# Attention, then a routed feed-forward layer: k of the first two batches and a quarter of the last sums on VectorE, loads re-cut, 79 expert blocks

### Which function is being tuned?

```python
q, k, v = heads(x @ q_w.T + q_b), heads(x @ k_w.T + k_b), heads(x @ v_w.T + v_b)
q, k = apply_rope(q), apply_rope(k)
probs = softmax(einsum('bhqd,bhkd->bhqk', q, k) * Dh ** -0.5)
x = layernorm(x + merge(probs @ v) @ out_w.T + out_b)

p = sigmoid(x @ gate_w.T);  p = p / sum(p)
w, idx = top_k(p, 2);       w = w / sum(w)
gate, up = split(x @ gate_up_proj[e])          # for each expert e
y[e] = (silu(gate) * up) @ down_proj[e]
x = layernorm(x + sum over the two experts of w * y[e])
```

### What was edited?

For batches 0 and 1, the k half of turn and split is done by VectorE instead of GpSimd, k's projection goes to `ps_score` without waiting for the shared bank, and its high plane's six stack DMAs are issued by ScalarE. x is held in one ring of four for both q/k and v. The rotation tables are loaded ahead of the other constants. The gate/up weights come in eight pieces, the pad rows in eight pieces in iterations 5 to 12. `NBLK` is 79 instead of 80. In the tail the tiles 3, 7, ..., 31 are summed in place by VectorE, two `scalar_tensor_tensor` each.

```diff
-NBLK += NBLK % 2
+BY_VECTOR = range(GT - 1, TILES, GT)
+BY_TENSOR = [t for t in range(TILES) if t not in BY_VECTOR]
-        WGU_AT = (0, 0, 4, 5)
+        WGU_AT = (0, 0, 0, 0, 4, 5, 6, 7)
+        PADS_AT = range(5, 13)
+        BY_DVE = (0, 1)
+        BY_ACT = (0, 1)
+        def part(b, j):
+            return ps_score[:, b, 0:2].rearrange("p c t -> p (c t)") if b in BY_DVE and j else unit(f"qk{j}")
 # SyncE
-            sp.dma_start(xT_qk[:, 0], xT_c[:, :, 0:S]).then_inc(s_xqk[0], 16)
             sp.dma_start(wqk[:], wqkT.rearrange("(c p) n -> p c n", p=P)).then_inc(s_wqk, 16)
+            sp.dma_start(xT_b[:, 0], xT_c[:, :, 0:S]).then_inc(s_xT[0], 16)
             sp.dma_start(bqk_sb[:], bqk).then_inc(s_wqk, 16)
-            sp.dma_start(cst[:], const).then_inc(s_const, 16)
+            sp.dma_start(cst[:, 0:ROTATION], const[:, 0:ROTATION]).then_inc(s_rot, 16)
+            sp.dma_start(xT_b[:, 1], xT_c[:, :, S:2 * S]).then_inc(s_xT[1], 16)
+            sp.dma_start(cst[:, ROTATION:], const[:, ROTATION:]).then_inc(s_const, 16)
 ...
-                if i == 2:
-                    sp.dma_start(xs_dram[E * CAP:, :], pads[E * P:, :]).then_inc(s_padded, 16)
 ...
-                    for l in range(3):
-                        stack_plane(i - 1, 1, l)
+                    for l in range(1 if i - 1 in BY_ACT else 0, 3):
+                        stack_plane(sp, i - 1, 1, l)
+                for n, at in enumerate(WGU_AT):
 ...
+                if i in PADS_AT:
+                    n = DEAD * P // len(PADS_AT)
+                    a = (i - PADS_AT[0]) * n
+                    sp.dma_start(xs_dram[E * CAP + a:E * CAP + a + n, :], pads[E * P + a:E * P + a + n, :]).then_inc(s_padded, 16)
 # GpSimd
-                if runs(i, 1):
+                if runs(i, 1) and i - 1 not in BY_DVE:
                     split(i - 1, 1)
-                if runs(i, 0):
+                if runs(i, 0) and i not in BY_DVE:
                     turn(i, 1)
 # ScalarE
                             high_plane(i - 1, 1)
+                            if i - 1 in BY_ACT:
+                                stack_plane(act, i - 1, 1, 0)
 # VectorE
-            dve.wait_ge(s_w, 16 * N_W_DMA)
-            dve.wait_ge(s_setup_pool, 4)
             for i in range(ITERATIONS):
+                if i - 1 in BY_DVE:
+                    split(i - 1, 1)
+                if i in BY_DVE:
+                    turn_cos(i, 0)
+                    turn_cos(i, 1)
+                    turn(i, 1)
 ...
+            def add_answer(t, k):
+                g, m = t // GT, t % GT
+                if k == 0:
+                    dve.wait_ge(s_yt[CHUNK_OF[t]], 16)
+                else:
+                    dve.wait_ge(s_z, TOPK * BY_VECTOR.index(t) + k)
+                V_.scalar_tensor_tensor(out=x1[:, t, 0:D], in0=answers[g % 2][:, g // 2, m, (1 - k) * D:(2 - k) * D],
+                                        scalar=w_top[:, k, t:t + 1], in1=x1[:, t, 0:D], op0=ALU.mult,
+                                        op1=ALU.add).then_inc(s_z, 1)
             for t in range(TILES + 1):
 ...
+                if t < TILES and t % GT < TOPK:
+                    add_answer(t // GT * GT + GT - 1, t % GT)
 # TensorE
-                wait_bank(pe, i, name)
+                if not (b in BY_DVE and name == "qk1"):
+                    wait_bank(pe, i, name)
 ...
-            for t in range(TILES):
+            for t in BY_TENSOR:
```

More of the change, by code:

```diff
@@ L43 @@
 _at = 0
-for _name, _n in (("ident", P), ("before", P), ("cos", S), ("sin", 2 * S), ("expert", E),
+for _name, _n in (("cos", S), ("sin", 2 * S), ("ident", P), ("before", P), ("expert", E),
                   ("upto", E * E), ("first", E), ("base", E), ("place", 2), ("lower", 1), ("answer", TILES)):
@@ L48 @@
 NCONST = _at
+ROTATION = 3 * S
 UNITS = [
@@ L110, in build @@
         bo_sb = sb("bo_sb", [P, D])
-        xT_qk = sb("xT_qk", [P, 2, KC, S])
-        xT_v = sb("xT_v", [P, 2, KC, S])
+        xT_b = sb("xT_b", [P, 4, KC, S])
         xn = sb("xn", [P, ST, D])
@@ L198, in build, with summed @@
         sums = [banks[n // 2][:, n % 2 * D:(n % 2 + 1) * D] for n in range(SUMS)]
-        s_const, s_wqk, s_w, s_experts = (sem("const_loaded"), sem("qk_weights_loaded"), sem("weights_loaded"),
-                                          sem("experts_loaded"))
+        def summed(t):
+            return x1[:, t, 0:D] if t in BY_VECTOR else sums[t % SUMS]
+        s_rot, s_const, s_wqk, s_w, s_experts = (sem("rotation_loaded"), sem("const_loaded"), sem("qk_weights_loaded"),
+                                                 sem("weights_loaded"), sem("experts_loaded"))
         s_setup, s_setup_pool = sem("setup_vector"), sem("setup_pool")
-        s_xqk = [sem(f"xT_qk_loaded{u}") for u in range(2)]
-        s_xv = [sem(f"xT_v_loaded{u}") for u in range(2)]
+        s_xT = [sem(f"xT_loaded{u}") for u in range(4)]
         s_xn = sem("xn_loaded")
@@ L239, in build @@
         s_warm = sem("silu_table_loaded")
-        s_diag, s_sum = sem("weight_diagonals"), sem("answers_summed")
+        s_diag, s_sum, s_z = sem("weight_diagonals"), sem("answers_summed"), sem("answer_added_to_x1")
         s_zs, s_zm, s_zv, s_zr, s_zf, s_o = (sem("z_stats"), sem("z_moments"), sem("z_var_eps"), sem("z_rstd"),
@@ L279, in build, with stack_plane @@
         X = AX.X
+        def stack_plane(engine, b, j, l):
+            engine.wait_ge(s_high[j], b + 1)
+            if l:
+                engine.wait_ge(s_rope[j], ROPE * b + 3 + l)
+            for half in range(2):
+                for n in range(3 - l):
+                    at = half * PAIRS + (PAIR_AT[l] + n if j else PAIR_AT[n] + l)
+                    engine.dma_start(stacks[at:QROWS:2 * PAIRS, b % 3, j], planes[:, b % 2, 2 * j + half, l, :]
+                                     ).then_inc(s_stack[b % 3], 16)
+        def part(b, j):
+            return ps_score[:, b, 0:2].rearrange("p c t -> p (c t)") if b in BY_DVE and j else unit(f"qk{j}")
         block = ctx.enter_context(nc.Block())
@@ L292, in _ @@
                 sp.dma_start(dst, src).then_inc(s_w, 16)
[L294 to L303, removed]
-            for i in range(ITERATIONS):
[L306 to L310, removed]
-                if runs(i, 1):
+            for i in range(ITERATIONS):
+                if i >= 1 and runs(i + 1, 0):
                     if i >= 3:
                         sp.wait_ge(filled["vv"], i - 2)
-                    sp.dma_start(xT_v[:, 1 - u], xT_c[:, :, (i - 1) * S:i * S]).then_inc(s_xv[1 - u], 16)
-                if i == 2:
-                    sp.dma_start(xs_dram[E * CAP:, :], pads[E * P:, :]).then_inc(s_padded, 16)
[L317 to L322, removed]
+                    sp.dma_start(xT_b[:, (i + 1) % 4], xT_c[:, :, (i + 1) * S:(i + 2) * S]).then_inc(s_xT[(i + 1) % 4], 16)
                 if runs(i, 1):
@@ L326, in _ @@
                     for l in range(3):
-                        stack_plane(i - 1, 0, l)
+                        stack_plane(sp, i - 1, 0, l)
                 if runs(i, 3):
@@ L332, in _ @@
                 if runs(i, 1):
-                    for l in range(3):
-                        stack_plane(i - 1, 1, l)
+                    for l in range(1 if i - 1 in BY_ACT else 0, 3):
+                        stack_plane(sp, i - 1, 1, l)
+                for n, at in enumerate(WGU_AT):
+                    if at == i:
+                        chunk, e = n // 4, (n % 4) * (E // 4)
+                        sp.dma_start(wgu[:, chunk, e:e + E // 4],
+                                     gup[e:e + E // 4, chunk * P:(chunk + 1) * P, :].rearrange("e p f -> p e f")
+                                     ).then_inc(s_experts, 16)
+                if i in PADS_AT:
+                    n = DEAD * P // len(PADS_AT)
+                    a = (i - PADS_AT[0]) * n
+                    sp.dma_start(xs_dram[E * CAP + a:E * CAP + a + n, :], pads[E * P + a:E * P + a + n, :]).then_inc(s_padded, 16)
                 if i == B + 1:
@@ L354, in _ @@
             sp.wait_ge(s_be, 1)
-            sp.wait_ge(s_padded, 16 * (E + 1))
+            sp.wait_ge(s_padded, 16 * (E + len(PADS_AT)))
             sp.wait_ge(s_scat, 16 * TOPK * TILES)
@@ L361, in _ @@
             for u in range(4):
-                sp.wait_ge(s_ys[u], 16 * NBLK // 4)
+                sp.wait_ge(s_ys[u], 16 * len(range(u, NBLK, 4)))
             for n, (a, b) in enumerate(CHUNKS):
@@ L376, in _ @@
             pool.memset(V[:, :, :, :, DH:DH + 1], 1.0).then_inc(s_setup_pool, 1)
-            pool.wait_ge(s_const, 16)
-            pool.tensor_copy(x1[:, :, D], c("answer")).then_inc(s_setup_pool, 1)
-            pool.tensor_copy(running16[:, 0], c("first")).then_inc(s_running, 1)
+            pair = float(np.array([0x3F803F80], np.uint32).view(np.float32)[0])
+            k_rows = stacks[QROWS:P, :, 1].rearrange("p a h t -> p a (h t)").bitcast(F32)
+            pool.wait_ge(s_setup_pool, 3)
+            pool.memset(k_rows, pair).then_inc(s_setup_pool, 1)
```

(92 more changed lines are left out.)

### What does the profiler show before the change?

How to read it: one execution, slowest core, us unless ns; L and a number is a source line. 1 busy time by engine, 2 the same in 40 slices (tenths; PEclk the granted TensorE clock), 3 DMA queues, 4 the chain that set the end, 5 groups by cost and what they waited for, 6 DMA issues and landing times.

```text
span 643.0 us, 13627 instructions
## 1 busy us (share of the span) xinstructions
PE 557.5 (87%) x3976; PEld 424.0 (66%) x3976; DVE 381.2 (59%) x1082; ACT 339.2 (53%) x723; POOL 379.5 (59%) x465
## 2 busy tenths in 40 slices
PE   5377899999999999999999999723999999996993
PEld 3245676777677667677767666412888888885882
DVE  4155576877778787787777765332455555552331
ACT  1204657766765776676677557420455555530233
POOL 3845556778777877877877533541255555553232
PEclk8667899999999999999999989957899999999998
DMA  9374555355344435434533450116455555554952
GB/s 295 112 236 125 161 135 176 96 143 143 102 130 140 130 114 143 137 101 141 140 100 109 134 182 26 50 42 181 126 165 162 163 163 158 165 149 160 382 204 98
DMA packets 101463, 93.55 MB, mean 145 GB/s; under 512 B 8672, under 2 KB 92000, under 8 KB 101088
## 3 DMA queue, kind: packets, MB, share of 16 engines
q1 hardware_dynamic: 93648, 72.41, 38.0%
q0 software_dynamic: 6912, 18.95, 9.5%
q10 hardware_dynamic: 832, 1.32, 0.7%
HBM read 44.08 MB, written 27.36 MB: 111 GB/s over the span
## 4 chain that ended last, share of the span: by engine, by line
PE 64%; ACT 9%; DVE 9%; issue 6%; SPq 5%; DMA 3%; POOL 3%; ACTq 0%; POOLq 0%; DVEq 0%
PE ps_score L1032 11%; PE ps_unit L918 8%; PE ps_score L892 7%; PE ps_max L904 6%; PE ps_unit L939 5%; PE ps_unit L1046 5%; PE ps_unit L961 5%; PE ps_unit L924 4%; DVE negmax L665 3%; PE ps_score L1024 3%; SPq L302 3%; ACT x L539 2%; PE ps_score L1060 2%; DVE attn L692 2%; ACT probs L491 2%
## 5 line engine op out<-in xcount | busy, mean ns | idle before, releaser
L665 DVE TENSOR_REDUCE negmax<-ps_max 128x2 f32<-128x512 f32 x256 | 170.0, 685 | 60.1 <-PE ps_max L904 59.8
L491 ACT ACTIVATE probs<-ps_score 128x1024 f32<-128x1024 f32 x128 | 130.5, 1023 | 57.1 <-PE ps_score L892 51.5
L465 POOL DMA_INDIRECT ys_dram<-planes,answer_i x80 | 77.0, 962 | 72.5 <-issue 44.8
L904 PE MATMUL ps_max<-stacks 96*128 96x256 bf16 x512 | 101.5, 283 | 14.2 <-DMA stacks<-planes 11.4
L395 POOL DMA_INDIRECT xs_dram<-x,slot_i x64 | 63.5, 992 | 39.0 <-DVE slot_i L716 22.4
L1032 PE MATMUL ps_score<-wgu,V 128*128 x320 | 84.3, 387 | 0.0
L403 POOL TENSOR_TENSOR rope_b<-rope_b,cst 128x512 f32<-128x512 f32 x32 | 40.7, 1272 | 66.8 <-ACT rope_b L500 66.8
L892 PE MATMUL ps_score<-stacks 98*128 98x256 bf16 x512 | 78.3, 276 | 0.7 <-ACT probs L491 0.7
L918 PE MATMUL ps_unit<-xT_qk,wqk 128*128 128x256 f32 x256 | 67.4, 410 | 12.8 <-ACT rope_b L500 7.5
L904 PEld LDWEIGHTS ps_max<-stacks 96*128 96x128 bf16 x512 | 47.6, 100 | 43.9 <-DVE negmax L665 15.2
L939 PE MATMUL ps_unit<-probs,V 128*32 128x256 f32 x1024 | 69.7, 390 | 2.0 <-ACT rope_b L500 1.7
(11 more groups left out here) (143 smaller groups left out, 966.1 us busy)
## 6 DMA issues: line engine op xcount, KB each, us to landing
stacks<-planes SPq DMA_DIRECT2D x384, 64.0 KB
probs<-xs_dram SPq DMA_DIRECT2D x80, 129.0 KB, 2.2
xT_qk<-in_xT SPq DMA_DIRECT2D x16, 256.0 KB, 2.8
wgu<-in_gup SPq DMA_DIRECT2D x4, 1024.0 KB
xT_v<-in_xT SPq DMA_DIRECT2D x16, 256.0 KB, 2.8
xn<-in_x SPq DMA_DIRECT2D x16, 256.0 KB
stacks<-ys_dram SPq DMA_DIRECT2D x3, 1024.0 KB, 11.7
wgu<-ys_dram SPq DMA_DIRECT2D x3, 1024.0 KB, 13.8
```

Of the source, the lines that this page charges most:

```text
L465: pool.indirect_dma_start(out=ys_dram, out_offset=bass.IndirectOffsetOnAxis(ap=answer_i[:, u4:u4 + 1], axis=0), in_=yb[:, u4, :], in_offse ...
L491: nc.scalar.activation(probs[:, slot], ps_score[:, pair % 2], ACT.Exp, scale=SCALE).then_inc(s_exp, 1)
L665: V_.tensor_reduce(negmax[:, :, h // 8, h % 8], ps_max[:, h % 2], X, ALU.max, negate=True).then_inc(s_red, 1)
L904: mm = T.matmul(ps_max[:, head % 2, qt, :], stacks[0:QROWS, b % 3, 0, head, qt * P:(qt + 1) * P], stacks[0:QROWS, b % 3, 1, head, :], star ...
```

### What were the times without the change?

| | |
|---|---|
| time, median of 3 | 646.96 us |
| profiled execution: its time, its span | 644.86 us, 643.0 us |
| TensorE / VectorE / ScalarE / GpSimd busy | 87% / 59% / 53% / 59% |
| granted TensorE clock, mean | 0.937 |
| memory traffic over the span | 111 GB/s |
| VectorE `scalar_tensor_tensor`, 128x256 from PSUM (L673) | x64, 479 ns |

### What was predicted before the run?

The prediction took SyncE's issue of stack transfers to bound the head and TensorE the attention after it and the tail. 9 + 1.6 + 9.7 = 20.3 us off 646.96 gave about 626.5 us, range 620 to 634.

### Faster or slower?

The kernel now needs 3.3% less time.

| | before | after |
|---|---|---|
| time, median of 4 | 646.88 us (646.42 to 647.31) | 625.78 us (624.12 to 627.51) |
| profiled execution: its time, its span | 644.86, 643.0 us | 626.62, 624.8 us |

The ratio is 0.9674 (95% interval 0.9644 to 0.9704), so about 21.1 us less. The profiled pair differs by 18.2 us; single executions of the changed kernel lie up to 3.4 us apart.

What follows compares the result with a forecast made beforehand.

Steps and rivals of the forecast that it cites:

- Issues on the SyncE queue bound the head, and the 9 us stay: Start to attention: SyncE's issue of stack transfers bounds it; six a batch to ScalarE and an earlier start save 9 us.
- these 16.9 us: Attention: TensorE's iteration behind batch 0's first maxima took 16.9 us (34.73 to 51.6), so the next starts near 46.
- One block fewer is 1.62 us: Expert blocks: one block fewer is one step of 1.62 us, entered as 1.6 us.
- Eight tiles at 1.29, less 0.7: Tail: TensorE bounds it; eight of 32 tiles leave it, 10.4 us, less 0.7 for program order and closer answer transfers: 9.7.
- The other side: Full iterations: eight pad pieces hold up stacks, 3.43 us each; 27.4 us come back, 654 us; slower by over 0.2%: 0.03.

Runs made afterwards that it cites:

- a kernel with the same head: The changed kernel, but tile 31 is summed by TensorE again, so VectorE takes seven tiles; 625.9 us, ratio 0.9667 to the kernel before.

### Why the time came out as forecast, and which step did not hold

The forecast was 626.5 us (620 to 634), a sum of 9 us for the head, 1.6 for the block and 9.7 for the tail. Measured were 625.78 us before 646.88. The three terms of the profiled pair are 8.3, 1.6 and 8.8, and 0.5 was given back between attention and experts: 18.2 us together. The large terms were each 0.7 to 0.9 us too high for the traces. That the forecast still lies within 1 us of the median is partly luck: the medians differ by 21.1 us, and the other 2.9 are only how the profiled executions lay to their medians.

**Main cause.** Two stretches at the ends, each about half. With the head put back the kernel was 8.5 us faster than before instead of 21.1, with the tail put back 10.5 us (each to about 2 us). The tail fell from 50.4 to 41.6 us because VectorE, busy for less than half of it before, sums tiles that TensorE paid 1.29 us each for. In the head, the first exponentials of the softmax start 4.7 us earlier (46.9 instead of 51.6), and TensorE no longer waits 3.43 us for batch 1's bfloat16 planes. The larger part of the head hangs on those planes being in place when TensorE wants them: with k's path as before, the new loads and the new tail together were 17.3 us faster than the kernel before, where the new tail without the new loads was 8.5.

**"Issues on the SyncE queue bound the head, and the 9 us stay": the start held, its worth did not.** The forecast said that the first maxima would start near 29 instead of 34.73 and the next iteration near 46 instead of 55.02; they came at 28.99 and 46.72. The 28.99 is in part luck, as a kernel with the same head had 30.85, and still ended its attention at 408.3, earlier than the changed one (409.2). The forecast booked the gain to six issues handed to ScalarE and an earlier k. With k's path entirely as before and only the new loads (pads in pieces later on, one load of x a batch instead of two), the first maxima were back at 34.27, yet the wait was gone and the first addition of the residual came at 83.5, 6.0 us earlier than before, of 7.7 in all. With ScalarE's six issues alone undone, the first maxima went 3.2 us later and the end of the attention only 0.9. What failed is that the forecast took the pad rows for a risk only, and not for what stood in front of batch 1: its 24 issues took 18.53 us behind them and 15.95 without them, from 33.23 instead of 34.69. The first iteration of maxima takes 16.2 to 17.9 us wherever it starts, and in the kernel before batch 1's planes came 3.43 us after its end. The forecast had also taken these 16.9 us as fixed: in the changed kernel they were 17.9, since VectorE was still splitting batch 1's k when the first maxima came, and TensorE then waited 1.35 us for it instead of 0.36.

**How two causes hid each other.** With the pads put back into one transfer ahead of batch 1, and the new path of k kept, the end of the attention was only 1.2 us later, though 18 issues took 16.41 instead of 12.30 us. Either part removes the wait; the second then has less left to win. Undone one at a time, the pads cost 1.2 us at the end of the attention and k's path 2.3, together less than half of the head's 7 to 8.

**The clock took back part of the earlier start.** From the first exponentials to the first residual addition the kernel before took 37.9 us (51.6 to 89.5), the one with the old path of k 32.3 (51.2 to 83.5) and the changed one 34.9 (46.9 to 81.8), for the same 238 matmuls. Before against old path of k, the 5.6 us are 3.5 of TensorE's busy time (31.50 against 28.04, granted clock 0.86 against 1.00) and 2.1 of idle time. TensorE had stood for 3.43 us and then ran at 0.50 of the clock from 54 to 60 us. The Trainium skill, page "TensorE: Matmul & The Clock Gate", section "HAM oscillation — how this bites in real kernels", describes this, waits for data after which the next work starts at the lower clock; the trace of the kernel before agrees. But the changed kernel has no such wait and lost time in the same way: 0.72 and 0.88 of the clock from 48 to 60 us, and 30.84 us of busy time. That is 2.8 us more than with the old path of k and accounts for the whole difference of the two stretches, 34.9 against 32.3. So of its 4.3 us earlier first exponentials only 1.7 arrived at the first residual addition. Another kernel with the same head stood in between, 33.8 us at 0.95. Why the clock was granted differently, these traces do not show: TensorE stood idle for 1.08 us before it fell (until 48.17 us) in the changed kernel, and for 1.01 us (until 52.47) with the old path of k, where it stayed at 1.00.

**"One block fewer is 1.62 us": held.** The block loop went from 142.0 to 140.4 us.

**"Eight tiles at 1.29, less 0.7": the mechanism held, the deduction was too small and had another source.** Eight tiles are 10.4 us; 8.8 arrived. Seven of them give 9.1, and 8.4 showed up to the statistics of tile 28 (37.3 to 28.8 us), 0.6 short, where the first matmuls ran at a lower clock (0.82 against 0.88 in the first ten full microseconds). The eighth, in the last group, brought 0.3 of its 1.29: the end then hangs on a chain of statistics and GpSimd's work for the last chunks of tiles, and with that tile back on TensorE the tail was 42.0 instead of 41.6 us. The forecast took off 0.7 us for program order and transfers, where 1.6 were missing; VectorE still idled 1.40 us in each group of 3.89 us. The 479 ns that it took for a product were near (454 ns measured, operands in SBUF).

**The other side did not come.** The pads in eight pieces inside the full iterations were to cost up to 27.4 us: from the first to the last residual addition it is 327.4 us, with the pads back in one transfer 327.8, before 328.0.

### What carries over to other kernels?

Before you book a gain to what a change adds, look at what it takes out of the way: a bulk transfer in front of the one that the next stage waits for costs its own issue and slows those behind it. An earlier start is not yet a gain: the same matmuls took 28.0 to 31.5 us here, by the clock that was granted. Where two parts of a change both remove the same wait, undo both together as well, or each looks smaller than it is. When work is taken from the engine that bounds a pipeline's tail, the last group needs its own look: there the chain behind that engine ends the kernel, and the tile taken away bought 0.3 to 0.4 of its 1.29 us.

### What did the runs show of the hardware?

Issuing a 64 KB transfer costs SyncE 0.66 to 0.69 us (15.95 for 24, 12.45 for 18) with no bulk transfer ahead, but 0.77 and 0.83 (18.53 and 19.86 for 24) and 0.91 (16.41 for 18) while the transfer of the pad rows, memory to memory, is under way. ScalarE paid 0.7 to 0.9 (4.25 and 5.30 for 6). The Trainium skill, page "DMA: Bandwidth & Descriptors", section "Issuing engines are not separate DMA queues", says that starting transfers on several engines only saves the time to initiate them, usually small beside the transfer. With six issues a batch back on SyncE the first maxima came 3.2 us later here, and the end of the attention 0.9.

GpSimd and VectorE slow each other. Timeline of the changed kernel, batches 0 and 1, and the tail:

```profile
14.81 0.69 DVE L686 TENSOR_TENSOR rope_a<-rope_a,rope_b 128x512 f32<-128x512 f32 x1
...
14.88 1.63 POOL L426 TENSOR_TENSOR rope_b<-rope_a,planes 128x512 f32<-128x512 f32 x1 [0.73 <-ACT planes L527]
...
23.91 1.52 POOL L420 TENSOR_TENSOR rope_a<-rope_a,rope_b 128x512 f32<-128x512 f32 x1
24.42 1.56 DVE L686 TENSOR_TENSOR rope_a<-rope_a,rope_b 128x512 f32<-128x512 f32 x1
...
612.42 0.46 DVE L922 SCALAR_TENSOR_TENSOR x<-stacks,w_top,x 128x256 f32<-128x256 f32 x1
...
613.28 1.25 POOL L493 TENSOR_TENSOR y<-y,half_neg 128x4 f32<-128x4 f32 x1
```

GpSimd's subtraction takes 1.15 us where it has the memory to itself and 1.63 here; VectorE's addition goes from 0.69 to 1.56 us for the same shape; GpSimd's power over 128x4 from 1.01 in the tail before to 1.25 beside VectorE's sums. The Trainium skill, page "SBUF — State Buffer", section "SBUF: two separate sides", says why: the two share a port pair. Whichever starts first, an operation of VectorE with two inputs in SBUF (against one of GpSimd that reads SBUF) or one of GpSimd, holds it to its end, and the other waits. The trace agrees: VectorE's addition, begun at 24.42, ended at 25.98, behind GpSimd's, which ran from 23.91 to 25.43.
